# Two small groups of TensorE matmuls: residual tiles as transposes with the 8-row matmuls after them, and an output projection over 128 rows

### Which function is being tuned?

```python
# first block: modulated linear, LayerNorm, attention with 8 heads of 16, then
for e in range(4):                          # four tiles of 128 tokens
    m = 128 // 2 ** e                       # 128, 64, 32, 16 features
    out = attn_out[:, tile_e, :m] @ o_w[:m, :m].T + o_b[:m]      # zero in the other columns
    x1[:, tile_e] = x[:, tile_e] + y[:, tile_e] + pad(out)
# second block: modulated linear, attention between 16 heads of one token, modulated linear, then
gate = softmax(x2 @ Wg + bg); combine_w = top-2 of gate, normalised     # 8 experts
output = 0
for e in range(8):
    h = gelu(x2 @ W1[e] + b1[e])
    output += (h @ W2[e] + b2[e]) * combine_w[..., e]
result = x1 + output                        # so: x1 + combine_w @ b2 + the experts' weighted h @ W2
```

### What was edited?

In `attn_out` each tile's matmul goes over all 128 rows (before: 128, 128, 64 and 32 rows for tiles 0 to 3). In `start_output` the residual tile is written by a TensorE transpose in place of a matmul with the identity, and both tiles' transposes come first, both 8-row matmuls behind them; only the first instruction on the bank has `start`, only the last has `stop`.

```diff
@@ def attn_out(u)
                 for i in range(TU):
                     e = (u % HALVES) * TU + i
-                    rows = min(P, PAD * (D >> e) // DH0)
+                    rows = P
                     here = slice(i * P, (i + 1) * P)
@@ def start_output(u)
                 for t in range(TU):
-                    mm(PB[:, INITB, t * P:(t + 1) * P], x1T[:, ucols(u, t)], ident, start=True, stop=False)
-                    last = mm(PB[:, INITB, t * P:(t + 1) * P], combT[:, t * P:(t + 1) * P], b2[:, :], start=False, stop=True)
+                    mm(PB[:, INITB, t * P:(t + 1) * P], x1T[:, ucols(u, t)], ident, start=(t == 0), stop=False, is_transpose=True, skip_group_check=True)
+                for t in range(TU):
+                    last = mm(PB[:, INITB, t * P:(t + 1) * P], combT[:, t * P:(t + 1) * P], b2[:, :], start=False, stop=(t == TU - 1), skip_group_check=True)
                 last.then_inc(s["init_ps"], 1)
```

### What did one profiled run look like?

How to read it: one execution, slowest core, us unless ns; L and a number is a source line. 1 busy time by engine, 2 the same in 40 slices (tenths; PEclk the granted TensorE clock), 3 DMA queues, 4 the chain that set the end, 5 groups by cost and what they waited for, 6 DMA issues and landing times.

```text
span 285.0 us, 4275 instructions
## 1 busy us (share of the span) xinstructions
PE 233.0 (82%) x1657; PEld 180.2 (63%) x1657; DVE 186.3 (65%) x341; ACT 133.5 (47%) x283; POOL 73.7 (26%) x49
## 2 busy tenths in 40 slices
PE   3948222869988787799889997988999979999995
PEld 3446121424454146586765995776599869998995
DVE  3553998888966772677979259796925888570212
ACT  1312001026723722335686664578666785557440
POOL 4499999920003100003000074000006600000000
PEclk9975555555995579669999999999999999999999
DMA  6801970000007089000000000000000000000000
GB/s 174 351 0 27 121 73 0 2 2 1 0 2 291 6 105 116 2 0 2 2 1 2 2 0 18 2 3 0 2 2 1 3 18 0 2 0 22 0 2 18
DMA packets 5746, 9.83 MB, mean 35 GB/s; under 512 B 790, under 2 KB 4958, under 8 KB 5470
## 3 DMA queue, kind: packets, MB, share of 16 engines
q1 hardware_dynamic: 5726, 9.56, 16.3%
HBM read 5.84 MB, written 0.52 MB: 22 GB/s over the span
## 4 chain that ended last, share of the span: by engine, by line
PE 55%; DVE 22%; ACT 9%; issue 4%; DMA 4%; POOL 3%; SPq 2%; DVEq 0%; ACTq 0%; POOLq 0%
PE PB L588 15%; PE PB L453 6%; PE PB L568 5%; DVE nmax L990 4%; PE PB L570 4%; PE PB L569 4%; PE PB L481 4%; PE PB L471 4%; DMA qst<-parts 3%; DVE pT L960 3%; PE PB L434 3%; ACT pT L783 3%; POOL early L216 3%; ACT hT L847 2%; SPq L278 2%
## 5 line engine op out<-in xcount | busy, mean ns | idle before, releaser
L847 ACT ACTIVATE hT<-PB,early_in 128x256 f32<-128x256 f32 x128 | 51.0, 473 | 32.7 <-PE PB L570 32.3
L588 PE MATMUL PB<-w,hT 128*128 128x128 f32 x512 | 63.0, 276 | 0.0
L588 PEld LDWEIGHTS PB<-w,hT 128*128 128x128 f32 x512 | 60.2, 192 | 0.4
L990 DVE TENSOR_REDUCE nmax<-PB 128x1 f32<-128x512 f32 x64 | 40.6, 684 | 9.7 <-PE PB L453 9.4
L568 PE MATMUL PB<-x2h,w1h 128*128 128x256 f32 x128 | 42.1, 329 | 2.7 <-ACT hT L847 2.4
L783 ACT ACTIVATE pT<-PB 128x512 f32<-128x512 f32 x64 | 35.1, 595 | 12.3 <-PE PB L471 12.0
L453 PE MATMUL PB<-kst,qst 96*128 96x512 bf16 x64 | 26.9, 482 | 13.5 <-ACT early L760 7.1
L569 PE MATMUL PB<-x2l,w1h 128*128 128x256 f32 x128 | 36.8, 288 | 0.0
L570 PE MATMUL PB<-x2h,w1l 128*128 128x256 f32 x128 | 36.8, 287 | 0.0
L1127 DVE SCALAR_TENSOR_TENSOR xT<-PB,comb,xT 128x128 f32<-128x128 f32 x48 | 14.6, 346 | 28.8 <-PE PB L588 28.5
L471 PE MATMUL PB<-qst,kst 99*128 99x256 bf16 x128 | 26.7, 326 | 7.7 <-ACT pT L783 7.5
(11 more groups left out here) (143 smaller groups left out, 342.5 us busy)
## 6 DMA issues: line engine op xcount, KB each, us to landing
hT<-in_w SPq DMA_DIRECT2D x1, 2048.0 KB, 10.5
w<-in_w SPq DMA_DIRECT2D x1, 2048.0 KB
qst<-parts SPq DMA_DIRECT2D x12, 128.0 KB, 5.0
kst<-parts SPq DMA_DIRECT2D x12, 128.0 KB, 5.9
late_in<-in_late SPq DMA_DIRECT2D x1, 718.0 KB, 6.5
xT<-in_xT SPq DMA_DIRECT2D x2, 256.0 KB, 4.1
out<-xT SPq DMA_DIRECT2D x4, 128.0 KB, 1.8
early_in<-in_early SPq DMA_DIRECT2D x1, 278.5 KB, 3.1
```

Source lines behind the costliest of these rows:

```text
L588: last = mm(PB[:, OUTB[e], t * P:(t + 1) * P], hT[:, k % RING, f, t * P:(t + 1) * P], w2[:, e, f, :], start=(f == 0), stop=(f == FT - 1))
L847: go(hT[:, k % RING, f, :], PB[:, HIDB + f // 2, (f % 2) * UT:(f % 2 + 1) * UT], ACT.Gelu_apprx_tanh, bias=early_in[:, EARLY["b1"]][:, e * ...
L990: v_.tensor_reduce(nmax[:, u, i, h:h + 1], PB[:, MAXB + n % 2, :], AX.X, ALU.max, negate=True).then_inc(s["smax_red"], 1)
```

### How fast was the old version?

| | |
|---|---|
| median of 3 runs | 287.38 us (287.08 to 287.66) |
| profiled execution: its own time, its span | 286.79 us, 285.0 us |
| mean granted clock of TensorE over the span | 0.856 |
| PE busy | 233.0 us (82%), 1657 matmul instructions |
| DVE busy | 186.3 us (65%) |
| ACT busy | 133.5 us (47%) |
| chain that ended last | PE 55%, DVE 22%, ACT 9% |

### Faster or slower?

The edit saved 0.86% of the run time.

| | before | after |
|---|---|---|
| median of 20 runs each | 287.50 us (286.71 to 289.58) | 285.94 us (283.34 to 288.34) |
| profiled execution: its own time, its span | 286.79 us, 285.0 us | 283.34 us, 281.5 us |
| mean granted clock | 0.856 | 0.859 |
| PE busy | 233.0 us, 1657 matmul instructions | 228.2 us, 1649 |

The ratio of after to before is 0.9914, with a 95% interval of 0.9887 to 0.9942, so 1.7 to 3.2 us faster, with 2.5 in the middle. The ratio leaves out runs more than 1.5% above the fastest of their kernel, five of the changed kernel's twenty and none of the twenty before, and so flatters the change; over all runs the medians differ by 1.56 us and the means by 1.83. The changed kernel's runs lie much wider apart than those of before, and its profiled execution is its fastest.

A forecast was written before the change was run, and what follows sets the result against it. TensorE's in-order stream was taken as the limit in both places; 1.83 us from the first contents plus 0.40 and 0.30 from the projection made 2.5 us, giving 284.8 us, range 284.1 to 286.1.

The forecast's parts named there:

- the largest term: Accumulator's first contents, units 0, 1 and 3: 1.46 us falls to 0.85, 0.61 us a unit, 1.83 us in all.
- two switches of height fewer: In each unit's first contents, going between 128 and 8 rows costs about 0.20 us more; two fewer save 0.39 us.
- the 128-row projection in unit 1: Output projection's four instructions at about half clock fall from 1.44 to 0.84 us; of 0.60 us half counted, 0.30.
- a moved low stretch: Around unit 0's start, low clock lasts some 3 us longer, eats the gain, ends at about 288.2 us; slower 0.04.
- the projection in unit 3: Output projection's four instructions fall from 0.84 to 0.44 us; VectorE waited for it, in the chain: 0.40 us.
- the first contents were worth nothing: In unit 2, TensorE stands idle 1.83 us soon after, until ScalarE has made a GELU tile, so no gain there.

### Why the prediction came out

Predicted were 284.8 us (284.1 to 286.1) and faster at 0.90; measured were 285.94, and a ratio that stands for 2.5 us. The direction and the mechanism of the largest term were right, and the median lies within the range, 1.1 us above the forecast and 0.2 below its upper end. That it lies there is in part luck: three terms were wrong, and their errors have opposite signs.

The main cause, and the one of the same size in every trace, is TensorE's stream in the accumulator's first contents. Two transposes and then both 8-row matmuls take 0.86 us instead of 1.46, and everything behind is 0.60 us earlier in units 0, 1 and 3 alike: 1.8 us. With this part alone, the kernel's trace showed 0.58, then 1.17 us, and 0.6 more at the last unit. The prediction had 0.61 a unit and 1.83 together, split into 0.22 for two instructions fewer and 0.39 for two switches of height fewer. A kernel with only the order changed took 1.09 us for the step, so the switches are 0.37 and the transposes 0.23.

The first term that was mis-sized is the 128-row projection in unit 1, put at 0.30 us (0.60, half of it counted). In the first pair of traces it stands for 1.87 us, as much as the first contents in three units. Directly, its four instructions go from 1.44 us to about 0.75 at half clock (the next matmul starts 0.76 us after them, 120.21 against 119.45, where it was 1.45). The rest comes with the clock, which is back at 2.4 GHz some 3 us earlier.

In all eight profiled executions this followed the projection. Where the clock had fallen at 86 us, in the stage before (the first group), it returned at 123.6 us with 128 rows (one trace) and at 126.4 to 126.9 without (three). Where it had fallen at about 90 us or later (the second group), it returned at 120.7 to 121.0 with 128 rows (three) and at 123.9 without (one). The low stretch around this projection, from fall to return, lasted 6.8 us in each of the four traces with 128 rows and 10.2 in each of the four without, whenever it began (113.7 to 116.7 us), so the earlier return is not that of an earlier fall.

What this is worth depends on how the earlier part of the execution went. The stretch from the row maximum just ahead of unit 0's experts to unit 0's first contents was 14.89 to 15.01 us without the 128 rows and 13.02 with them in the first group, and 14.47 and 13.73 to 13.75 in the second: 1.9 to 2.0 us, or 0.7. The second figure is smaller from both sides. Without the 128 rows TensorE is the limit, and in the second group its clock was back 2.5 to 3.0 us earlier than in the first. With them the chain from 117 to 127 us is VectorE's row maxima and gate and equally long in both groups (11.52 to 11.54 us up to the first contents), but in the second the matmuls ahead of it ran wholly at half clock, and that is 0.7 us. The prediction feared that a moved low stretch would last 3 us longer around unit 0 and eat the whole gain; there it became 3.4 us shorter. How the chip decides on the clock was not tried, only that the projection's form goes with it.

The second is the projection in unit 3, put at 0.40 us, since VectorE waited for it and it stood in the chain. TensorE did save 0.38 us (0.84 to 0.46), and nothing of it arrived (the changed kernel was 3.29 us earlier there and 2.94 at ScalarE's next table load): VectorE's `gate` ran into a GpSimd instruction and took 0.57 us in place of 0.19, ending when that one did. A wait that ends earlier only counts if the next thing that holds the engine moves as well. Before the run with only the projection changed, the loss was expected to lie in a wait of the gate for ScalarE's exponential. That was wrong too: its trace shows the same 0.58 us beside GpSimd.

For unit 2 the prediction said that the first contents were worth nothing, because TensorE then idles until ScalarE has made a tile. That is true of the chain up to there, but the sum had no term for what a longer idle stretch does. It grew from 1.83 to 3.0 us, and to 2.4 with either part of the change alone. Of five traces with a stretch longer than before and not filled, two (2.99 us with the whole change, 2.41 with the first contents alone) show the clock falling to half at its end or just behind it for about 3.4 us, which cost 1.4 to 1.5 us; the other three (3.00, 2.40 and 2.16) show no fall. So the longer low stretch that the prediction feared does appear, in unit 2 and at half the price. With 20 transposes that nothing reads in the stretch, the one profiled execution kept the clock full, the added work cost no time, and the changed kernel came to a median of 284.45 us (282.95 to 286.36) from 285.62.

The fall can take back part of the gain, but the medians are not fully explained. What the traces show without such a fall adds up to 0.61 + 0.60 + 0.60 + 1.87 = 3.7 us, against 1.6 in the medians and 2.5 by the ratio. Both profiled executions of the changed kernel lie below the medians of their sets: 283.34 us without the fall (median 285.94), and 284.39 with it (median 285.62). None near or above the median was profiled, so what slows them stays open, and how often the clock falls in unit 2 can't be said. Part of the spread lies elsewhere for certain: the kernel before has a third of its runs near 289 us, and has them still when its idle stretch is filled.

The switch between heights agrees with the Trainium skill (TensorEngine Tiling, Key Properties), where a change of tiling mode drains TensorE: the 8-row pair took 0.41 us behind 128-row matmuls, and both pairs together 0.64, so 0.22 to 0.23 for the one behind its like. That these heights count as such modes is not shown here, only the cost.

### What carries over to other kernels?

Read the start-to-start times of small matmuls, not their count: neighbours of another height cost 0.2 us each way here, and grouping them, or running short ones over all rows, removes it. Follow each gain to the next wait, and to the idle stretches it lengthens on TensorE: here one of 1.8 us showed no fall of the clock, and at 2.2 to 3.0 us two of five traces showed one, which cost 1.4 to 1.5. Where a kernel's runs spread by more than the change is worth, compare traces at like instructions and pair those whose clock fell at the same time.

### What did the runs show of the hardware?

- An f32 transpose is one TensorE instruction of 0.11 us, an f32 matmul of 128 columns two; 8-row matmuls can be accumulated onto transposes.
- Four instructions at heights of 64 and 32 rows took 0.84 us at full clock, at 128 rows 0.46.
- A stretch at half clock lasted 6.8 us where those four, within it, ran over 128 rows, and 10.2 where they ran over 64 and 32, in four traces each.
- The clock fell behind idle stretches of 2.41 and 2.99 us in two executions, and not behind those of 3.00, 2.40 and 2.16 in three others; in one execution it stayed full over a stretch filled for the most part with transposes.
- A small VectorE operation with two SBUF inputs took 0.57 us instead of 0.19 when it started 0.19 us into a GpSimd operation of 0.73, and ended 0.03 us after that one.
